# Per-bank waits for the output products, and expert weights split ahead of their stage, in a two-layer attention and expert kernel

## What was changed

The wait ahead of a block's first output product, which was for all four banks of the block before, is made ahead of each bank. The 16 expert weight pieces of layer 1 are loaded one in each block of the dense stage, split there by ScalarE (after slice 1) and VectorE (after slice 4), and both halves are stored to DRAM. `invert` no longer splits; it loads the 32 halves (512 KB each) into their places and waits for them.

```diff
@@ Shared
+        self.w_kept = {half: nc.dram_tensor("experts1_" + half, [2 * E, P, 4 * D], F32, kind="Internal").ap()
+                       for half in ("high", "low")}
@@ invert, sync
-                for n, (src, high_half, low_half) in enumerate(weights):
-                    if n >= RAW:
-                        sp.wait_ge(w_low, n - RAW + 1)
-                    sp.dma_start(raw[n % RAW].rearrange("p (a c) -> p a c", c=src.shape[-1]), src
-                                 ).then_inc(loaded_w[n % RAW], 16)
+                for n, halves_of in enumerate(weights):
+                    for half, dst in halves_of.items():
+                        sp.dma_start(dst.bitcast(F32), sh.w_kept[half][n]).then_inc(loaded_w, 16)
+                if weights:
+                    sp.wait_ge(loaded_w, len(weights) * 32)
@@ invert, vector
-                def split(n):
-                    _, high_half, low_half = weights[n]
-                    dve.wait_ge(w_high, n + 1)
-                    dve.tensor_tensor(low_half, raw[n % RAW], high_half.bitcast(F32), ALU.subtract).then_inc(w_low, 1)
...
-                    if i % 2 and i // 2 < len(weights):
-                        split(i // 2)
@@ invert, scalar
-                    if i % 2 == 0 and i // 2 < len(weights):
-                        n = i // 2
-                        act.wait_ge(loaded_w[n % RAW], (n // RAW + 1) * 16)
-                        act.activation(weights[n][1], raw[n % RAW], ACT.Copy).then_inc(w_high, 1)
@@ ffn_blocks, sync (layer 1)
+                    def store_piece(n):
+                        sp.wait_ge(piece_low, n + 1)
+                        for half in ("high", "low"):
+                            sp.dma_start(sh.w_kept[half][bass.ds(n, 1)].rearrange("o p c -> p (o c)"),
+                                         piece_of[half][:].bitcast(F32)).then_inc(piece_stored, 16)
+
                     def step(n, j, e):
                         if not fixed(n) or n >= 2:
                             sp.wait_ge(x_added, n - 1)
                         sp.dma_start(x_old[j % 2][:], tiles_of(sh.x_kept, n)).then_inc(loaded_x[j % 2], 16)
+                        if not fixed(n) or n:
+                            store_piece(n - 1)
+                        src = d["L1_ffn_w1" if j % 2 == 0 else "L1_ffn_w2"]
+                        sp.dma_start(piece[:].rearrange("p (a c) -> p a c", c=src.shape[-1]),
+                                     src[bass.ds(e, 1)].rearrange("o (a p) c -> p (o a) c", p=P)).then_inc(piece_loaded, 16)
 
                     blocks(sp, step)
+                    store_piece(NB - 1)
+                    sp.wait_ge(piece_stored, NB * 32)
@@ ffn_blocks, tensor
-                    if f == 0:
-                        pe.wait_ge(out_copied, n * BT)
                     for t in range(BT):
+                        if f == 0 and (not fixed(n) or n):
+                            pe.wait_ge(out_copied, (n - 1) * BT + (t + 1))
@@ ffn_blocks, scalar, after the high half of slice f
+                        if not moe and f == 1:
+                            act.wait_ge(piece_loaded, (n + 1) * 16)
+                            if there(n - 1):
+                                act.wait_ge(piece_stored, n * 32)
+                            act.activation(piece_of["high"][:], piece[:], ACT.Copy).then_inc(piece_high, 1)
@@ ffn_blocks, vector (layer 1), after the low half of slice f
+                    PIECE_AT = 4
+                        if f == PIECE_AT:
+                            dve.wait_ge(piece_high, n + 1)
+                            dve.tensor_tensor(piece_of["low"][:], piece[:], piece_of["high"][:].bitcast(F32), ALU.subtract
+                                              ).then_inc(piece_low, 1)
```

More of the change, by code:

```diff
@@ L1386, in invert @@
         CONSTS = 4
[L1387 to L1391, removed]
+        loaded_w = sem("loaded_w")
         with nc.Block() as block:
@@ L1585, in ffn_blocks @@
             shift_by = sb("shift_by", [P, BT])
+            piece = sb("piece", [P, 4 * D])
+            piece_of = {half: sb("piece_" + half, [P, 4 * D], F32R) for half in ("high", "low")}
             stats = sb("stats", [P, 2, BT, 6])
@@ L1619, in ffn_blocks @@
             normal = [sem(f"normal{k}") for k in range(2)]
+            piece_loaded = sem("piece_loaded")
+            piece_high = sem("piece_high")
+            piece_low = sem("piece_low")
+            piece_stored = sem("piece_stored")
             b1_summed = sem("b1_summed")
@@ L2360, in layer1_experts @@
                   for half in ("high", "low")}
-            pieces = [(sh.dram[name][e].rearrange("(a p) c -> p a c", p=P),
-                       *(w[half][:, e].rearrange("p a c -> p (a c)") for half in ("high", "low")))
-                      for e in range(E) for name, w in (("L1_ffn_w1", w1), ("L1_ffn_w2", w2))]
+            pieces = [{half: w[half][:, e].rearrange("p a c -> p (a c)") for half in ("high", "low")}
+                      for e in range(E) for w in (w1, w2)]
             invert(nc, sh, "invert1", slots, token_of, row_of, pieces)
```

## What the kernel has to compute

```python
# layer 0, experts: 8 of them, each gets 1024 tokens (FF = 1024)
h = gelu(einsum('ecd,edf->ecf', layernorm(routed), w1) + b1[:, None, :])
out = routed + einsum('ecf,efd->ecd', h, w2) + b2[:, None, :]
...
# layer 1, dense feed-forward on every token (FF = 1024)
x = x_q + o @ Wo.T
h = gelu(layernorm(x, g1, be1) @ W1.T + b1, approximate=False)
x = x + h @ W2.T + b2
x = x_old + layernorm(x, g2, be2)
...
# layer 1, experts: 8 of them, the best two of each token (F = 512)
h = silu(einsum('td,edf->etf', flat, w1))
y = einsum('etf,efd->etd', h, w2)
out = einsum('etd,te->td', y, cw)
```

## Where the time went without the edit

| what | value |
|---|---|
| median of three runs | 3739.94 us |
| the profiled execution, its own time | 3742.72 us |
| its span | 3741.0 us |
| PE, PEld busy share of the span | 84%, 67% |
| DVE, ACT, POOL busy share | 66%, 58%, 20% |
| DMA | 365.85 MB, mean 98 GB/s |
| 2600 to 2700 us (dense stage): PE, DVE, ACT, POOL busy | 93.85, 67.28, 50.91, 30.42 us of 100 |
| the same stretch, granted TensorE clock, GB/s | 0.95, 17 GB/s |
| 3100 to 3150 us (`invert`): PE, DVE, ACT, POOL busy | 19.91, 50.00, 21.98, 27.06 us of 50 |
| 3300 to 3400 us (experts of layer 1): PE busy, clock | 99.58 us of 100, 1.00 |

### One profiled run, no edit

The page is one execution under the profiler, slowest core; times in us unless marked ns, Lnnn a source line. Parts: engine busy times, 40 slices in busy tenths (PEclk is TensorE's granted clock), DMA queues, the critical chain, the costliest instruction groups (busy, mean ns, idle before and its releaser), DMA issues. The chain is left out here.

```text
span 3741.0 us, 83949 instructions
## 1 busy us (share of the span) xinstructions
PE 3129.3 (84%) x24330; PEld 2507.5 (67%) x24331; DVE 2462.3 (66%) x9422; ACT 2169.3 (58%) x4611; POOL 760.6 (20%) x937
## 2 busy tenths in 40 slices
PE   7999999995676599978888988869999854999990
PEld 5666666665555488866666666658888742888880
DVE  5666676668788544428888888856766558444446
ACT  6777777775422455538888888845454534444440
POOL 0000000004200311101111111103222215555550
PEclk9999999995699799989999999979999755999995
DMA  1000000001244322227767776730000122222228
GB/s 46 23 18 23 23 18 23 23 1 54 102 146 143 122 91 90 62 68 226 220 217 222 228 224 216 222 109 12 24 17 23 57 80 81 74 73 73 73 69 295
DMA packets 284247, 365.85 MB, mean 98 GB/s; under 512 B 23200, under 2 KB 244000, under 8 KB 283680
## 3 DMA queue, kind: packets, MB, share of 16 engines
q1 hardware_dynamic: 256272, 301.32, 25.1%
q0 software_dynamic: 19200, 52.45, 4.5%
q10 hardware_dynamic: 8592, 10.09, 0.8%
HBM read 277.14 MB, written 86.64 MB: 97 GB/s over the span
## 5 line engine op out<-in xcount | busy, mean ns | idle before, releaser
L611 ACT ACTIVATE att_probs<-att_probs,att_negmax 128x256 f32<-128x256 f32 (+1 forms) x2048 | 834.3, 473 | 130.5 <-DVE att_negmax L767 130.0
L542 PE MATMUL att_probsT_ps<-ident,att_probs 128*128 128x128 f32 x3584 | 562.3, 284 | 114.6 <-ACT att_probs L611 114.3
L542 PEld LDWEIGHTS att_probsT_ps<-ident,att_probs 128*128 128x128 f32 x3584 | 394.9, 142 | 320.4 <-issue 213.3
L1914 DVE TENSOR_TENSOR ffn_hT_low<-ffn_h,ffn_hT_high 128x512 fp32r<-128x512 f32 x256 | 204.5, 799 | 356.0 <-ACT ffn_hT_high L1821 356.0
L767 DVE CUSTOM_DVE_ANT_0 att_probs<-att_scores,att_bias 128x256 f32<-128x256 f32 x1024 | 376.4, 419 | 7.8 <-issue 3.9
L778 DVE COPY att_probsT<-att_probsT_ps 128x384 f32<-128x384 f32 (+1 forms) x512 | 317.7, 621 | 87.7 <-PE att_probsT_ps L542 84.8
L619 ACT ACTIVATE att_probsT<-att_probsT_ps 128x384 f32<-128x384 f32 (+1 forms) x512 | 276.8, 541 | 165.9 <-PE att_probsT_ps L542 163.8
L1816 ACT ACTIVATE ffn_h<-ffn_h_ps,ffn_b 128x512 f32<-128x512 f32 x256 | 176.0, 688 | 337.2 <-PE ffn_h_ps L1746 337.1
L767 DVE CUSTOM_DVE_ANT_0 att_probs<-att_scores,att_mask 128x128 f32<-128x128 f32 (+1 forms) x1024 | 316.7, 353 | 27.2 <-issue 27.1
L1757 PE MATMUL ffn_o_ps<-ffn_w_high,ffn_hT_high 128*128 128x256 f32 x1024 | 295.9, 289 | 39.8 <-DVE ffn_r L1988 26.8
L1757 PE MATMUL ffn_o_ps<-ffn_w_low,ffn_hT_high 128*128 128x256 f32 x1024 | 290.1, 283 | 0.0
(11 more groups left out here) (282 smaller groups left out, 7170.6 us busy)
## 6 DMA issues: line engine op xcount, KB each, us to landing
att_bias<-in_fside_Bx16xSxS SPq DMA_DIRECT2D x512, 256.0 KB, 3.3
v_kept<-balanced_v SPq DMA_DIRECT2D x32, 512.0 KB, 2.9
ffn_raw_w<-in_L_ffn_w SPq DMA_DIRECT2D x16, 1024.0 KB, 6.9
att_v<-v_kept SPq DMA_DIRECT2D x32, 512.0 KB, 5.9
combine_row<-rows_out SPq DMA_DIRECT2D x32, 512.0 KB, 10.9
att_ctx<-in_ctx SPq DMA_DIRECT2D x32, 256.0 KB, 2.9
x_res<-in_x SPq DMA_DIRECT2D x32, 256.0 KB, 3.2
rows_in<-L0rows_z SPq DMA_DIRECT2D x32, 256.0 KB, 2.1
```

Source lines behind the costliest of these rows:

```text
L542: last = pe.transpose(p_t[h % 2][:, to:to + P], probs[:, h % RING, at:at + P], sh.ident[:])
L611: last = act.activation(out, out, ACT.Exp, bias=negmax[:, h % RING, t:t + 1], scale=-1.0)
L1914: dve.tensor_tensor(hT["low"][:, f % HRING, :], h[:, f % 2, :], hT["high"][:, f % HRING, :].bitcast(F32), ALU.subtract).then_inc(h_low, 1)
```

## Expected

The prediction took TensorE to pace the dense stage, with each block hanging on a loop the change lengthens. It summed +60 (dense stage) - 8 (layer 0) - 20 (`invert`), about +32 us: 3772 us, range 3730 to 3810.

## Timing with the edit

Change in run time: -0.59%.

The kernel after the change takes 3718.99 us, the median of four runs (3715.46 to 3721.04), against 3740.62 us before (the median of four): a ratio of 0.9941 with a 95% interval of 0.9927 to 0.9956, so it is faster by some 22 us, where 32 us slower was forecast. The profiled execution took 3719.88 us, its span is 3718.1 us.

A forecast was written before the change was run, and what follows sets the result against it.

The forecast's parts named there:

- ScalarE asks for the piece when its load has only just been issued, and stands: Dense stage, slice 1: ScalarE's new copy asks at 2757.2, the load is issued only then, ScalarE stands until about 2766.
- The four transfers take 8 to 11 us: Dense stage, one queue: old x, two stores and the piece, 2 MB together, estimated at 8 to 11 us.
- the way to 3700 us: Strongest opposite case: transfers within 5 us, TensorE's pace kept, per-bank wait saves 15 us; faster by over 0.2%: chance 0.22.
- Slice 4's hidden product starts 1.5 us later: Dense block: after ScalarE's late copy and slice 2's GELU, this product, before at 2766.51, starts about 1.5 us later.
- A block grows by 3 to 6 us, about +60 us over 16: Dense stage: the lengthened loop through load, copy, subtraction and addition into x adds 3 to 6 us per block, about +60.
- ScalarE's backlog: Dense block, after the late copy: ScalarE's delayed work holds VectorE's addition into x back by another 1 us or so.
- TensorE sets the pace of the kernel before: Dense stage: TensorE sets the pace of 16 blocks, nearly 27 us each, each hanging on a loop the change lengthens.
- the wait of 26.8 us: TensorE's wait for emptied banks: some 15 of 26.8 us go in the dense stage; 13 us more lie in layer 0.
- Where the new loop sets the pace, the wait per bank is worth nothing: Dense stage: the some 15 us taken out of bank waits bring no gain where the lengthened loop sets the pace.
- the new loop: Dense block: addition into x, SyncE's transfers, ScalarE's copy and GELU, hidden product, VectorE's 2 us subtraction, next addition; 3 to 6 us longer.
- Layer 0 gives 8 us: Layer 0's experts: the wait per bank takes perhaps 8 of the 13 us waited there for emptied banks.
- `invert` gives 20 us: `invert`: 32.8 us of subtractions go, but GpSimd's chain and 57 to 75 us of loads hold it; 20 of 95 off.

## Afterwards

### Why the prediction was wrong

The main cause of the measured 22 us is the wait per bank: alone it makes the kernel 44 us faster (3695.2 against 3739.6 us), 15.1 us in layer 0's experts and 30.5 us in the dense stage. The expert weight pieces alone make it no faster (3743.0 us). With the wait per bank in, the pieces take 24 us of that back (3719.0 us with both): they save 20 us in `invert` and cost 42 us in the dense stage, 34 us of these because a piece is loaded too late. The forecast had 3772 us; step by step:

- *ScalarE asks for the piece when its load has only just been issued, and stands.* Right: ScalarE waited for pieces 14 times, 80.1 us in all.
- *The four transfers take 8 to 11 us.* Right: in a middle block the copy began 8.6 us after the addition into x that lets SyncE issue them. So the way to 3700 us that the forecast named, transfers done within 5 us, is not the way in which the kernel became faster.
- *Slice 4's hidden product starts 1.5 us later.* Too much: it started 10.3 us after the addition into x in that block, and 10.2 us before the change; over the twelve blocks in the middle of the stage 10.7 against 9.9 us on average. With the wait per bank alone it is 7.7 us, so the load does cost 3.0 us here, but the wait per bank had made room for 2.3 of them.
- *A block grows by 3 to 6 us, about +60 us over 16.* This step failed. Against the kernel before, the twelve blocks in the middle grew by 1.1 us in all (323.7 against 322.6 us). The stage grew by 11.6 us, and the last two blocks account for that, with 28.0 and 29.5 us instead of 21.8 and 24.0 (20.4 and 23.5 us with the pieces issued early).

  What failed above all is the second half of the block, from slice 4's hidden product to the addition into x: the forecast took its 16.9 us as given and laid some 3 us on top, for the new subtraction and ScalarE's backlog. It measured 16.9 us again in that block, and 16.3 against 17.0 us on average over the twelve. The backlog was even larger than thought (slice 4's low half began 8.5 us after the hidden product instead of 4.4 us), and the subtraction took 1.22 us. But up to the addition into x VectorE, now behind, was no longer held up by GpSimd, which is 3.9 us less on two operations, and its 1.2 us of idle time were gone.

  That those lengths came from GpSimd is shown by the kernel before with GpSimd's two additions cut to one column: 2.33 and 3.43 us became 0.69 and 1.22 us, and the block went from 27.1 to 24.4 us. That it was VectorE's being behind that ended this hold, the other kernels bear out: with the pieces issued early, slice 4's low half began 4.4 us after the hidden product and the product with g2 took 3.43 us again. In the twelve middle blocks of all five kernels with full additions (before, the change, the wait per bank alone, the pieces alone, the pieces issued early), GpSimd held VectorE up between that low half and the addition into x wherever the low half began 4.2 to 5.7 us after the hidden product, and nowhere it began 6.3 to 8.5 us after.
- *TensorE sets the pace of the kernel before.* Only in part: the block of 27.1 us had some 2.5 us in it that the wait per bank alone takes out, 1.1 us of them the wait (2.04 to 0.97 us) and the rest the lower clock behind it (0.58 over the next 4.1 us, 1.00 with the wait per bank alone). The forecast counted the wait of 26.8 us and took 15 us off, with nothing for the clock.
- *Where the new loop sets the pace, the wait per bank is worth nothing.* Wrong in sum: with the pieces in, putting the one wait for all banks back made the dense stage 17.3 us longer (489.4 against 472.1 us), though ScalarE's waits for the pieces were there in both. By blocks it held in part: seven of the twelve in the middle were no longer for it, and three of 31.3 to 31.4 us, in which GpSimd held VectorE up, make nearly all of the difference there.
- *Layer 0 gives 8 us.* It gave 14.7 us: the whole 13.0 us wait for emptied banks there was gone, not a part of it.
- *`invert` gives 20 us.* It gave 20.8 us. Of the two things that were to hold it, the loads were not one: they ran at some 420 GB/s and were done in 43 us. The chain of VectorE and GpSimd, 2.13 us a chunk, held it.

The Trainium skill, page "SBUF — State Buffer", section "Who interferes with whom", says that VectorE and GpSimd share a port pair that one instruction holds to its end, that a VectorE operation with two SBUF inputs contends for it with a GpSimd instruction that reads SBUF, and that the order of issue decides who blocks. The traces agree in part. In a block of the kernel before, VectorE's product with g2 ended 1.1 us after GpSimd's addition had let go (2781.73 against 2780.64 us). In the kernel after, with VectorE first, GpSimd's addition of 2.4 us took 6.14 us, but it had also to let pass operations of VectorE that started after it, so there the order alone did not decide.

### What to carry to other kernels

Issue a load that another engine needs at a fixed point of a loop ahead of waits that the load itself has no need of: moved, with two stores, ahead of one semaphore wait in the same queue, it gave 34 us in the dense stage here. Split a wait by what each consumer needs, and price a wait that is taken away with the clock behind it: by difference it was over half of the 2.5 us per block here. And where two engines hold each other up, a change that shifts one of them by a few microseconds (4 us here) can hand back more than the work it adds, so adding new work to old durations can give the wrong length for a block.

### What the runs showed of the hardware

Whether a GpSimd addition that waits comes next went both ways. In a block of the kernel after, one (the addition of b2 into x) began at 2766.85 and VectorE's operations that started later, at 2767.17, 2768.30, 2768.90 and 2770.04, all ran at their short lengths; the addition ended at 2772.99, 2.35 us after VectorE had gone over to work with a single input at 2770.64, and 2.40 us is its length when it begins first. With the pieces issued early, the same addition began at 2748.05, 0.02 us after an operation of VectorE, and did come next: the product with g2, which VectorE started at 2748.64 without a gap, took 3.43 us and ended at 2752.07, 1.1 us after the addition at 2750.99. What decides between the two stays open.

A wait of TensorE of 2.04 us was followed by a granted clock of 0.58 over 4.1 us, one of 3.09 us by 0.50, and one of 0.97 us by 1.00. The length alone does not decide. In the kernel after, one of 1.97 us was followed by 1.00 and one of 2.06 us (at 2563.75) by 0.58; with the pieces alone, another of 3.08 us (at 2852.75) was followed by 1.00. In the twelve middle blocks of the kernel before, waits of 1.9 to 2.3 us for the banks were followed by a lower clock ten times; with the wait per bank alone, waits of 0.9 to 1.3 us never were.
